# Gathering coded weights: GpSimd's program without its loop, with resident codes, two row buffers and one store per tile

## The chip, the cores and the metric

The kernel runs on one core of a Trainium2 chip. The metric is the device time of one execution in microseconds (us).

## The reference

Two transformer layers on 1,024 tokens of width 512, float32, each residual sum followed by a layer norm. What matters here is the second of the four stages, a gated feed-forward whose three weight matrices are given as codes into a codebook of 8,192 entries of 8 numbers:

```python
def _L0_ffn_ref(x, codebook, idx_gate, idx_up, idx_down):
    def _dequant(codebook, idx):
        return codebook[idx].reshape(idx.shape[0], -1)
    Wg = _dequant(codebook, idx_gate)   # 1376 x 512 from 1376 x 64 codes
    Wu = _dequant(codebook, idx_up)     # 1376 x 512
    Wd = _dequant(codebook, idx_down)   # 512 x 1376
    g = jnp.einsum('bsh,ih->bsi', x, Wg)
    u = jnp.einsum('bsh,ih->bsi', x, Wu)
    h = jax.nn.silu(g) * u
    return jnp.einsum('bsi,hi->bsh', h, Wd)
...
x = _layernorm(x + _L0_attn_ref(x, ...))
x = _layernorm(x + _L0_ffn_ref(x, ...))
x = _layernorm(x + _L1_attn_ref(x, ...))
x = _layernorm(x + _L1_ffn_ref(x, ...))
```

## The kernel before

The four stages run one after the other as A (attention), B (coded feed-forward), C (attention with decay) and D (feed-forward with integer weights). Every engine has its own program, a list of functions in the order of the stages, and semaphores order them. Float32 products are made of three matmuls of rounded high and low parts (L417 to L419).

Stage B walks over 11 tiles of 128 rows of the gate and up matrices (the last has 96). The weights of a tile come in two ways. The whole gate part (64 columns of codes) and 48 or 56 of the 64 columns of the up part are gathered by GpSimd: one indirect DMA for each column of codes fetches 8 numbers for each of 128 rows (L811). The other up columns and all of down are picked by TensorE: it multiplies one-hot rows by the codebook (L1007), and VectorE masks and sums (L1286, L1294). `up_columns` gives 48 gathered columns for even tiles and 56 for odd ones, so a tile has 112 or 120 gathers, 1,272 in all.

GpSimd's program for this, `gather_gpsimd`, begins at the start of the kernel, while stage A runs on the other engines. Tile 0 stands ahead of a loop, tiles 1 to 8 are the loop's four turns of two tiles, and tiles 9 and 10 stand behind it. `codes_at` holds the codes of one tile and `gathered_rows` its rows, each with a gate half (k = 0) and an up half (k = 1). A half is gathered, and when eight more gathers have been issued in the other half, GpSimd waits for the first half's rows to land, stores them to a scratch tensor in HBM (`wdram`, L791) and loads the half's codes of the next tile (`load_idx`, L375). So each tile has two stores and two loads of codes, each pair standing between two gathers. A one-element addition (`pool_pace`, L809) stands ahead of the first gather of each half. The rows of the last tile are not stored; TensorE turns them straight from `gathered_rows`.

SyncE loads everything else. In `start_sync` it loads the codes of tile 0 (two DMAs) and then x; the weights of stage A follow on its queue. In stage B its function `load` brings, for each tile, the picked codes, waits for the tile's stores (`written`, L909) and for a free stage buffer, and loads the two halves from `wdram` into `stage[par]` (L921, L923). TensorE transposes them in `turn` (L981): the gate half of tile t+1 near the end of tile t's picking, the up half one round later; for the last tile it waits for the gathers themselves (L965), and turns the up half between the two halves of its own products, L1076 to L1081. TensorE, VectorE and ScalarE walk over the tiles in a loop of their own (`tiles`, L871), two tiles to a turn.

Of the kernel before, what the change touches and what calls it, by code (L numbers as in the profile page):

```python
# [15 lines left out]
F32 = mybir.dt.float32  # L16
# [9 lines left out]
P = 128  # L26
# [134 lines left out]
def build(nc, x, w_q, w_k, w_v, w_o, codebook, book_rows, idx, picked_idx, qkv_w, out_w, gate_w, norm_w, decay,  # L161
          wf_gate, wf_up, wf_down, scales, out, wdram, phases="ABCD"):
    ctx = ExitStack()
    with ctx:
# [13 lines left out]
        pool_pace = sb("pool_pace", [1, 2])  # L178
# [5 lines left out]
        codes_at = sb("codes_at", [P, 2, D // CODE], U32)  # L184
        gathered_rows = sb("gathered_rows", [P, 2, D])
# [185 lines left out]
        idx_loaded = [sem(f"idx_loaded{k}") for k in range(2)]  # L371
        first_idx_loaded = [sem(f"first_idx_loaded{k}") for k in range(2)]

        def load_idx(e, k, t, loaded):
            e.dma_start(codes_at[:, k, :].bitcast(I32), idx[bass.ts(t, 1), k, :, :].rearrange("a p c -> (a p) c")  # L375
                        ).then_inc(loaded[k], 16)

        def start_sync(e):
            if "B" in phases:

                load_idx(e, 0, 0, first_idx_loaded)
                load_idx(e, 1, 0, first_idx_loaded)
            e.dma_start(acc[:], x.rearrange("(t p) d -> p t d", p=P)).then_inc(x_loaded, 16)

# [393 lines left out]
        if "B" in phases:  # L778
            gathered = [sem(f"gathered{k}") for k in range(2)]
            written = [sem(f"written{k}") for k in range(2)]  # L780
            N_CODES = D // CODE
            paced = sem("paced")
            IN_FLIGHT = 8

            def gather_gpsimd(e):


                def write(k, t, par):
                    cols = N_CODES if k == 0 else up_columns(par)
                    e.wait_ge(gathered[k], 16 * ((t + 1) * N_CODES if k == 0 else gathered_up_to(t, par)))  # L790
                    e.dma_start(wdram[bass.ts(t * 2 + k, 1), :, 0:cols * CODE].rearrange("a p c -> (a p) c"),  # L791
                                gathered_rows[:, k, 0:cols * CODE]).then_inc(written[k], 16)

                def body(t, par, first, last):

                    m = FLAST if last else P
                    for k in range(2):
                        if not first:
                            e.wait_ge(paced, t * 2 + k)
                        if first:  # L800
                            e.wait_ge(first_idx_loaded[k], 16)
                        else:
                            e.wait_ge(idx_loaded[k], t * 16)
                        if not first:
                            e.wait_ge(written[k], t * 16)
                        for c in range(N_CODES if k == 0 else up_columns(par)):
                            if c == 0:

                                e.tensor_tensor(pool_pace[:, k:k + 1], eps[0:1, :], eps[0:1, :],  # L809
                                                ALU.add).then_inc(paced, 1)  # L810
                            e.indirect_dma_start(gathered_rows[0:m, k, c * CODE:(c + 1) * CODE], None, codebook,  # L811
                                                 bass.IndirectOffsetOnAxis(ap=codes_at[0:m, k, c:c + 1], axis=0)
                                                 ).then_inc(gathered[k], 16)
                            if c == IN_FLIGHT:

                                if k and not last:
                                    write(0, t, par)
                                    load_idx(e, 0, t + 1, idx_loaded)
                                elif not k and not first:
                                    write(1, t - 1, 1 - par)  # L820
                                    load_idx(e, 1, t, idx_loaded)
                body(0, 0, True, False)
                with e.Fori(0, (FT - 3) // 2) as i:
                    body(i * 2 + 1, 1, False, False)
                    body(i * 2 + 2, 0, False, False)
                body(FT - 2, 1, False, False)
                body(FT - 1, 0, False, True)

            engines["gpsimd"].append(gather_gpsimd)


        def mlp(name, ready, second_half, arena_left, coded):
# [58 lines left out]
            def sync(e):  # L891
                def load(t, par, m):
                    rows = t * P if isinstance(t, int) else e.snap(t * P)
                    tiles2 = t * 2
# [3 lines left out]
                    if coded:  # L898
                        if not is_int(t, 0):
                            e.wait_ge(pick["codes_ready"], now)  # L900
                        arena_left(e)
                        e.sem_inc(may_load, 1)
                        e.dma_start(codes_d.bitcast(I32), picked_idx[bass.ds(now, 1), :, :].rearrange("a p c -> (a p) c")
                                    ).then_inc(pick["codes_loaded"], 16)
                        if is_int(t, FT - 1):
                            return
                        for k in range(2):
                            e.wait_ge(written[k], whole_tiles)
                        e.sem_inc(may_load, 1)  # L909
# [9 lines left out]
                    if coded:  # L919
                        cols = up_columns(par) * CODE  # L920
                        e.dma_start(stage[par][:, 0, :], wdram[bass.ds(tiles2 if isinstance(t, int) else e.snap(tiles2), 1), :, :].rearrange("k p c -> (k p) c")  # L921
                                    ).then_inc(done, 16)
                        e.dma_start(stage[par][:, 1, 0:cols],  # L923
                                    wdram[bass.ds(tiles2 + 1 if isinstance(t, int) else e.snap(tiles2 + 1), 1), :, 0:cols].rearrange("k p c -> (k p) c")
                                    ).then_inc(done, 16)
                        return
# [11 lines left out]
            per_load = 32 if coded else 48  # L938
# [23 lines left out]
            def tensor(e):  # L962
                def turn(k, t, par, m):
# [13 lines left out]
                    for c in range(KB):  # L977
                        rows = (down_rows if k == 2 else gathered_rows[:, k, :] if is_int(t, FT - 1)
                                else stage[par][:, k, :])
                        src = rows[:, c * P:(c + 1) * P]  # L980
                        op = e.transpose(banks[T_BANK + (par + k) % 2][:, c * P:(c + 1) * P], src, identity[:])  # L981
# [224 lines left out]
            def vector(e):  # L1206
# [51 lines left out]
                def gather(t, par, lows=None):  # L1258
# [6 lines left out]
                    def picked_rows(q):  # L1265

                        if q >= up_rounds:
                            return down_rows[:, (q - up_rounds) * w:(q - up_rounds + 1) * w]
                        first = up_columns(par) * CODE + q * w
                        rows = gathered_rows[:, 1, :] if is_int(t, FT - 1) else stage[par][:, 1, :]  # L1270
                        return rows[:, first:first + w]
# [545 lines left out]
def host_arrays(inputs):  # L1817
# [10 lines left out]
    idx = np.stack([tiles_of_rows(a["L0_idx_gate"]), up], 1)  # L1828
# [43 lines left out]
```

## Time and profile before

| | us |
|---|---|
| median of three runs (lowest to highest) | 3079.09 (3076.49 to 3085.01) |
| profiled execution, its time | 3076.27 |
| profiled execution, its span | 3074.70 |
| TensorE busy | 2978.8 (97%) |
| VectorE busy | 1955.6 (64%) |
| GpSimd busy | 1559.3 (51%) |
| ScalarE busy | 1294.6 (42%) |
| the 1,272 gathers, busy | 1233.8 |

The span runs from the first to the last instruction. Busy time of GpSimd counts the issuing of its DMAs, since it makes their descriptors itself. PE is TensorE's matmul, PEld its weight load, DVE VectorE, ACT ScalarE, POOL GpSimd, and SPq SyncE's queue. Of each engine's idle time the profile says what ended it; "issue" means that it waited for nothing that the profile shows. PEclk is the clock granted to TensorE, 1.00 at its upper level of 2.4 GHz and 0.50 at 1.2 GHz.

### The profile page before, as it was taken

The numbers are of one execution on the slowest core, as the hardware profiler recorded it, in microseconds if no ns is written. First come the engines' busy times: TensorE is split into PE (matmuls) and PEld (weight loads), VectorE is DVE, ScalarE is ACT, GpSimd is POOL, SyncE is SP. The second block draws the span as 40 slices with busy tenths as digits, with TensorE's granted clock in tenths as the row PEclk, the third lists the DMA queues.
The fourth block names the chain that finished last, engine by engine and source line by source line (L and its number), as shares of the span: only waits on it lengthen the run. The fifth ranks groups of instructions, "written<-read, shape, count | busy, mean of one in ns | idle before, by whom it ended". The sixth has DMA issues, their size and how long they took to land.

```text
span 3074.7 us, 61824 instructions
## 1 busy us (share of the span) xinstructions
PE 2978.8 (97%) x22572; PEld 2576.9 (84%) x22572; DVE 1955.6 (64%) x4328; ACT 1294.6 (42%) x2412; POOL 1559.3 (51%) x1570
## 2 busy tenths in 40 slices
PE   7999999999799999999998999999999999999898
PEld 6888888888699999989996888888888888888686
DVE  5667666676577787878777455555555545555656
ACT  4445444454222222212222655555555555555322
POOL 7777777777777777777775222222222222221000
PEclk9999999999799999999999999999999999999899
DMA  3111111110101111100001111111111111110111
GB/s 87 42 41 27 41 21 40 41 20 11 21 16 16 19 16 16 16 15 10 16 5 36 42 41 41 41 41 41 53 49 41 41 41 41 41 41 28 52 51 35
DMA packets 161654, 102.44 MB, mean 33 GB/s; under 512 B 53584, under 2 KB 138832, under 8 KB 161488
## 3 DMA queue, kind: packets, MB, share of 16 engines
q1 hardware_dynamic: 118704, 89.52, 9.7%
q0 software_dynamic: 42784, 10.59, 3.5%
q8 instruction: 119, 1.95, 0.3%
q14 instruction: 47, 0.39, 0.0%
HBM read 93.15 MB, written 6.85 MB: 33 GB/s over the span
## 4 chain that ended last, share of the span: by engine, by line
PE 94%; DVE 4%; ACT 1%; issue 1%; DMA 0%; SPq 0%; DVEq 0%; ACTq 0%
PE bank L417 24%; PE bank L418 24%; PE bank L419 23%; PE bank L1007 18%; PE bank L578 2%; PE bank L996 1%; PE bank L1472 1%; DVE acc L1190 1%; DVE stats L258 0%; DVE plain_code L1286 0%; DVE x_lo L248 0%; DVE bf_code L1278 0%; PE bank L331 0%; ACT plain_a L647 0%; PE bank L981 0%
## 5 line engine op out<-in xcount | busy, mean ns | idle before, releaser
L811 POOL DMA_INDIRECT gathered_rows<-in_codebook_dram,codes_at x1272 | 1233.8, 970 | 384.3 <-issue 380.5
L1007 PE MATMUL bank<-bf_code 128*128 128x128 bf16 x10080 | 599.4, 219 | 2.8 <-DVE bf_code L1278 1.6
L1007 PEld LDWEIGHTS bank<-bf_code 128*128 128x128 bf16 x10080 | 571.4, 98 | 17.1 <-issue 13.3
L1742 POOL TENSOR_TENSOR rounded_c<-plain_c,rounded_c 128x512 fp32r<-128x512 f32 x128 | 174.4, 1363 | 637.5 <-ACT rounded_c L1551 637.4
L417 PE MATMUL bank<-x_hi,rounded_c 128*128 128x512 f32 x1024 | 413.9, 404 | 5.7 <-ACT plain_c L1572 2.8
L419 PE MATMUL bank<-x_hi,rounded_c 128*128 128x512 f32 x1024 | 405.3, 396 | 0.0
L418 PE MATMUL bank<-x_lo,rounded_c 128*128 128x512 f32 x1024 | 405.0, 396 | 0.0
L1146 ACT ACTIVATE fp_code<-bank 128x512 f16<-128x512 f32 x210 | 125.3, 597 | 511.8 <-PE bank L996 511.8
L1648 DVE TENSOR_TENSOR plain_c<-plain_c,bank 128x512 f32<-128x512 f32 x256 | 175.0, 684 | 234.2 <-PE bank L419 234.2
L417 PE MATMUL bank<-rounded_a 128*128 128x512 f32 (+3 forms) x768 | 274.8, 358 | 10.6 <-DVE rounded_a L749 8.1
L418 PE MATMUL bank<-rounded_a 128*128 128x512 f32 (+3 forms) x768 | 267.1, 348 | 0.0
L419 PE MATMUL bank<-rounded_a 128*128 128x512 f32 (+3 forms) x768 | 266.7, 347 | 0.0
L417 PE MATMUL bank<-rounded_c 128*128 128x512 f32 (+3 forms) x768 | 262.2, 341 | 3.8 <-issue 1.6
L418 PE MATMUL bank<-rounded_c 128*128 128x512 f32 (+3 forms) x768 | 264.9, 345 | 0.0
L419 PE MATMUL bank<-rounded_c 128*128 128x512 f32 (+3 forms) x768 | 264.4, 344 | 0.0
L1278 DVE TENSOR_SCALAR bf_code<-fp_code,row_number 128x512 bf16<-128x512 f16 x840 | 258.9, 370 | 3.2 <-ACT fp_code L1146 2.3
L1656 DVE TENSOR_TENSOR rounded_c<-plain_c,rounded_c 128x512 fp32r<-128x512 f32 x128 | 88.1, 688 | 230.5 <-ACT rounded_c L1579 230.5
L419 PEld LDWEIGHTS bank<-x_hi,rounded_c 128*128 128x128 f32 x1024 | 192.7, 188 | 46.2
L417 PEld LDWEIGHTS bank<-x_hi,rounded_c 128*128 128x128 f32 x1024 | 193.0, 189 | 45.7 <-DVE x_lo L248 6.3
L418 PEld LDWEIGHTS bank<-x_lo,rounded_c 128*128 128x128 f32 x1024 | 193.2, 189 | 40.0
L1572 ACT ACT_TABLE_LOAD x128 | 164.2, 1283 | 108.3 <-PE bank L419 107.1
L1753 POOL TENSOR_TENSOR plain_c<-plain_c 128x512 f32<-128x512 f32 x64 | 83.0, 1297 | 241.4 <-ACT plain_c L1599 240.0
(145 smaller groups left out, 5687.6 us busy)
## 6 DMA issues: line engine op xcount, KB each, us to landing
plain_c<-in_qkv_w_dram SPq DMA_DIRECT2D x96, 256.0 KB, 3.3
gathered_rows<-in_codebook_dram,codes_at POOLq DMA_INDIRECT x1272
plain_a<-in_w_q_dram SPq DMA_DIRECT2D x8, 1024.0 KB
plain_a<-in_w_o_dram SPq DMA_DIRECT2D x8, 1024.0 KB
plain_c<-in_gate_w_dram SPq DMA_DIRECT2D x32, 256.0 KB, 2.7
plain_c<-in_out_w_dram SPq DMA_DIRECT2D x32, 256.0 KB, 2.6
plain_c<-in_decay_dram SPq DMA_DIRECT2D x32, 256.0 KB, 2.7
coded_weights_dram<-gathered_rows POOLq DMA_DIRECT2D x10, 256.0 KB, 2.4
```

Of the source, the lines that this page charges most:

```text
L417: e.matmul(out_ap, l_hi, r_hi, start=start, stop=False)
L418: e.matmul(out_ap, l_hi, r_lo, start=False, stop=False)
L419: return e.matmul(out_ap, l_lo, r_hi, start=False, stop=stop)
L811: e.indirect_dma_start(gathered_rows[0:m, k, c * CODE:(c + 1) * CODE], None, codebook, bass.IndirectOffsetOnAxis(ap=codes_at[0:m, k, c:c + ...
L1007: op = e.matmul(banks[G_BANK + q % 2][:, g * P:(g + 1) * P], row_hot[:, q % 2, b, g * P:(g + 1) * P], part[:, b, :], start=(b == 0 and n = ...
L1146: e.activation(spread[:, q % 2, :], banks[U_BANK + q % 2][:], ACT.Copy).then_inc(pick["spread_copied"], 1)
L1278: op = e.tensor_scalar(row_hot[:, q % 2, b, :], spread[:, q % 2, :], row_number[:, b:b + 1], None, ALU.is_equal)
L1572: e.activation(dst, banks[U + i % 2][:], ACT.Sigmoid if k == "g" else ACT.Silu).then_inc(c["unit_out"], 1)
L1648: e.tensor_tensor(proj[:, t, :], proj[:, t, :], banks[bank][:], ALU.add).then_inc(c["o_added"], 1)
L1656: e.tensor_tensor(lo, whole[k], hi.bitcast(F32), ALU.subtract).then_inc(c["part_ready"], 1)
L1742: e.tensor_tensor(c_lo[k], c_stage[k], c_hi[k].bitcast(F32), ALU.subtract).then_inc(c_ready[k], 1)
L1753: e.tensor_tensor(sum_sq[:, p, :], sum_sq[:, p, :], square, ALU.add).then_inc(c["sq_done"], 1)
```

## The change

- The codes of all 11 tiles stay in SBUF: `codes_at` grows from 512 to 5,632 bytes a partition, and the host lays the codes out by partition. SyncE loads tile 0's in one DMA ahead of x, and those of the other ten tiles (640 KB) in one DMA behind x and ahead of the weights of stage A. GpSimd loads no codes.
- `gathered_rows` has two buffers of both halves, used by the tile's parity (4,096 to 8,192 bytes a partition).
- A tile is stored once, gate and up columns side by side (896 or 960 numbers a row), behind the ninth gather of the next tile. Before tile t's first gather GpSimd waits for the store of tile t-2. SyncE loads a tile in one DMA.
- The loop and the one-element additions are gone: 11 tiles are written out.
- How many columns are gathered and how many are picked is as before.

```diff
@@ -175,14 +175,13 @@
         pace = sb("pace", [1, 1])
-        pool_pace = sb("pool_pace", [1, 2])
         scale_sb = sb("scale_sb", [P, 3])
...
         entry_number = sb("entry_number", [P, LO])
-        codes_at = sb("codes_at", [P, 2, D // CODE], U32)
-        gathered_rows = sb("gathered_rows", [P, 2, D])
+        codes_at = sb("codes_at", [P, FT, 2, D // CODE], U32)
+        gathered_rows = sb("gathered_rows", [P, 2, 2, D])
         stats = sb("stats", [P, TILES, 6])
@@ -368,19 +367,14 @@
-        idx_loaded = [sem(f"idx_loaded{k}") for k in range(2)]
-        first_idx_loaded = [sem(f"first_idx_loaded{k}") for k in range(2)]
-
-        def load_idx(e, k, t, loaded):
-            e.dma_start(codes_at[:, k, :].bitcast(I32), idx[bass.ts(t, 1), k, :, :].rearrange("a p c -> (a p) c")
-                        ).then_inc(loaded[k], 16)
+        first_idx_loaded, idx_loaded = sem("first_idx_loaded"), sem("idx_loaded")
...
             if "B" in phases:
-
-                load_idx(e, 0, 0, first_idx_loaded)
-                load_idx(e, 1, 0, first_idx_loaded)
+                e.dma_start(codes_at[:, 0, :, :].bitcast(I32), idx[:, 0, :, :]).then_inc(first_idx_loaded, 16)
             e.dma_start(acc[:], x.rearrange("(t p) d -> p t d", p=P)).then_inc(x_loaded, 16)
+            if "B" in phases:
+                e.dma_start(codes_at[:, 1:FT, :, :].bitcast(I32), idx[:, 1:FT, :, :]).then_inc(idx_loaded, 16)
@@ -777,54 +771,42 @@
             gathered = [sem(f"gathered{k}") for k in range(2)]
-            written = [sem(f"written{k}") for k in range(2)]
+            written = sem("written")
             N_CODES = D // CODE
-            paced = sem("paced")
             IN_FLIGHT = 8
...
+            def written_columns(par):
+
+                return (N_CODES + up_columns(par)) * CODE
+
             def gather_gpsimd(e):
...
-                def write(k, t, par):
-                    cols = N_CODES if k == 0 else up_columns(par)
-                    e.wait_ge(gathered[k], 16 * ((t + 1) * N_CODES if k == 0 else gathered_up_to(t, par)))
-                    e.dma_start(wdram[bass.ts(t * 2 + k, 1), :, 0:cols * CODE].rearrange("a p c -> (a p) c"),
-                                gathered_rows[:, k, 0:cols * CODE]).then_inc(written[k], 16)
-
-                def body(t, par, first, last):
-
-                    m = FLAST if last else P
+                def write(t):
+                    n = written_columns(t % 2)
+                    e.wait_ge(gathered[0], 16 * (t + 1) * N_CODES)
+                    e.wait_ge(gathered[1], 16 * gathered_up_to(t, t % 2))
+                    e.dma_start(wdram[t, :, 0:n], gathered_rows[:, t % 2, :, :].rearrange("p k c -> p (k c)")[:, 0:n]
+                                ).then_inc(written, 16)
+
+                def tile(t):
+                    m = FLAST if t == FT - 1 else P
+                    if t == 0:
+                        e.wait_ge(first_idx_loaded, 16)
+                    if t == 1:
+                        e.wait_ge(idx_loaded, 16)
+                    if t >= 2:
+                        e.wait_ge(written, (t - 1) * 16)
                     for k in range(2):
-                        if not first:
-                            e.wait_ge(paced, t * 2 + k)
-                        if first:
-                            e.wait_ge(first_idx_loaded[k], 16)
-                        else:
-                            e.wait_ge(idx_loaded[k], t * 16)
-                        if not first:
-                            e.wait_ge(written[k], t * 16)
-                        for c in range(N_CODES if k == 0 else up_columns(par)):
-                            if c == 0:
-
-                                e.tensor_tensor(pool_pace[:, k:k + 1], eps[0:1, :], eps[0:1, :],
-                                                ALU.add).then_inc(paced, 1)
-                            e.indirect_dma_start(gathered_rows[0:m, k, c * CODE:(c + 1) * CODE], None, codebook,
-                                                 bass.IndirectOffsetOnAxis(ap=codes_at[0:m, k, c:c + 1], axis=0)
+                        for c in range(N_CODES if k == 0 else up_columns(t % 2)):
+                            e.indirect_dma_start(gathered_rows[0:m, t % 2, k, c * CODE:(c + 1) * CODE], None, codebook,
+                                                 bass.IndirectOffsetOnAxis(ap=codes_at[0:m, t, k, c:c + 1], axis=0)
                                                  ).then_inc(gathered[k], 16)
-                            if c == IN_FLIGHT:
-
-                                if k and not last:
-                                    write(0, t, par)
-                                    load_idx(e, 0, t + 1, idx_loaded)
-                                elif not k and not first:
-                                    write(1, t - 1, 1 - par)
-                                    load_idx(e, 1, t, idx_loaded)
-                body(0, 0, True, False)
-                with e.Fori(0, (FT - 3) // 2) as i:
-                    body(i * 2 + 1, 1, False, False)
-                    body(i * 2 + 2, 0, False, False)
-                body(FT - 2, 1, False, False)
-                body(FT - 1, 0, False, True)
+                            if k == 0 and c == IN_FLIGHT and t > 0:
+                                write(t - 1)
+
+                for t in range(FT):
+                    tile(t)
@@ -891,7 +873,6 @@
-                    tiles2 = t * 2
@@ -904,8 +885,7 @@
                             return
-                        for k in range(2):
-                            e.wait_ge(written[k], whole_tiles)
+                        e.wait_ge(written, whole_tiles)
                         e.sem_inc(may_load, 1)
@@ -917,12 +897,9 @@
                     if coded:
-                        cols = up_columns(par) * CODE
-                        e.dma_start(stage[par][:, 0, :], wdram[bass.ds(tiles2 if isinstance(t, int) else e.snap(tiles2), 1), :, :].rearrange("k p c -> (k p) c")
-                                    ).then_inc(done, 16)
-                        e.dma_start(stage[par][:, 1, 0:cols],
-                                    wdram[bass.ds(tiles2 + 1 if isinstance(t, int) else e.snap(tiles2 + 1), 1), :, 0:cols].rearrange("k p c -> (k p) c")
-                                    ).then_inc(done, 16)
+                        n = written_columns(par)
+                        e.dma_start(stage[par].rearrange("p k c -> p (k c)")[:, 0:n],
+                                    wdram[bass.ds(now, 1), :, 0:n].rearrange("a p c -> (a p) c")).then_inc(done, 16)
                         return
@@ -935,7 +912,7 @@
-            per_load = 32 if coded else 48
+            per_load = 16 if coded else 48
@@ -975,7 +952,7 @@
-                        rows = (down_rows if k == 2 else gathered_rows[:, k, :] if is_int(t, FT - 1)
+                        rows = (down_rows if k == 2 else gathered_rows[:, t % 2, k, :] if is_int(t, FT - 1)
@@ -1267,7 +1244,7 @@
-                        rows = gathered_rows[:, 1, :] if is_int(t, FT - 1) else stage[par][:, 1, :]
+                        rows = gathered_rows[:, t % 2, 1, :] if is_int(t, FT - 1) else stage[par][:, 1, :]
@@ -1825,7 +1802,7 @@
-    idx = np.stack([tiles_of_rows(a["L0_idx_gate"]), up], 1)
+    idx = np.stack([tiles_of_rows(a["L0_idx_gate"]), up], 1).transpose(2, 0, 1, 3)
@@ -1865,7 +1842,7 @@
-    weights = nc.dram_tensor("coded_weights_dram", (2 * (FT - 1), P, D), F32, kind="Internal").ap()
+    weights = nc.dram_tensor("coded_weights_dram", (FT - 1, P, 2 * D), F32, kind="Internal").ap()
```

## Rows read from the trace of the kernel before

**Rows 1.** The page: busy us by engine; the chain that ended last, by engine.

```profile
PE 2978.8 (97%) x22572; PEld 2576.9 (84%) x22572; DVE 1955.6 (64%) x4328; ACT 1294.6 (42%) x2412; POOL 1559.3 (51%) x1570
...
PE 94%; DVE 4%; ACT 1%; issue 1%; DMA 0%; SPq 0%; DVEq 0%; ACTq 0%
```

**Rows 2.** Stretches: length, busy us and instructions by engine, PEclk, DMA share, GB/s.

```profile
807.00:1664.00 857.00, 825.96 (x11866) 771.06 (x11865) 668.34 (x1514) 177.01 (x299) 645.29 (x687) 0.99 0.10 15
```

**Rows 3.** Groups on POOL: count, busy us, mean ns, idle before and its releaser.

```profile
L811 POOL DMA_INDIRECT gathered_rows<-in_codebook_dram,codes_at x1272 | 1233.8, 970 | 384.3 <-issue 380.5 <-DMA gathered_rows<-in_codebook_dram,codes_at 3.7
...
L791 POOL DMA_DIRECT2D coded_weights_dram<-gathered_rows x20 | 12.0, 602 | 0.0
L375 POOL DMA_DIRECT2D codes_at<-in_idx_dram x20 | 11.4, 572 | 0.0
L809 POOL TENSOR_TENSOR pool_pace<-eps 1x1 f32<-1x1 f32 x22 | 5.5, 250 | 0.4
```

**Rows 4.** Waits of PE, 807 to 1664: total us, times, longest us.

```profile
PE bank L331 <- DVE acc L271: 9.4, 2, 4.8
```

**Rows 5.** Waits of SyncE's queue.

```profile
SPq L909 <- DMA coded_weights_dram<-gathered_rows: 127.4, 2, 105.3
```

**Rows 6.** Timeline, SyncE and PE: start us, us, instruction, idle before and releaser.

```profile
1524.59 0.43 SPq L923 DMA_DIRECT2D plain_code<-coded_weights_dram  x1
...
1559.76 0.60 PE L981 MATMUL bank<-identity,plain_code 128*128 128x128 f32 x4
```

**Rows 7.** Timeline, POOL and PE, the turn of the last tile's up half.

```profile
1649.58 0.91 POOL L811 DMA_INDIRECT gathered_rows<-in_codebook_dram,codes_at  x1 [0.30 <-issue]
...
1653.74 0.39 PE L419 MATMUL bank<-x_hi,rounded_code 128*96 128x512 f32 x1
...
1653.97 0.60 PE L981 MATMUL bank<-identity,gathered_rows 128*128 128x128 f32 x4
```

**Rows 8.** Timeline, POOL, a store and a load of codes in tile 9.

```profile
1448.50 0.94 POOL L811 DMA_INDIRECT gathered_rows<-in_codebook_dram,codes_at  x1 [0.30 <-issue]
1449.45 0.59 POOL L791 DMA_DIRECT2D coded_weights_dram<-gathered_rows  x1
1450.04 0.57 POOL L375 DMA_DIRECT2D codes_at<-in_idx_dram  x1
1450.91 1.00 POOL L811 DMA_INDIRECT gathered_rows<-in_codebook_dram,codes_at  x1 [0.30 <-issue]
```

**Rows 9.** Timeline, POOL: end of tile 2, starts of tiles 3 and 4.

```profile
448.36 0.94 POOL L811 DMA_INDIRECT gathered_rows<-in_codebook_dram,codes_at  x1 [0.30 <-issue]
...
449.66 0.96 POOL L811 DMA_INDIRECT gathered_rows<-in_codebook_dram,codes_at  x1 [0.15 <-issue]
...
608.50 0.96 POOL L811 DMA_INDIRECT gathered_rows<-in_codebook_dram,codes_at  x1 [0.15 <-issue]
```

**Rows 10.** Timeline, POOL, a gather of tile 0, ahead of the loop.

```profile
80.32 0.94 POOL L811 DMA_INDIRECT gathered_rows<-in_codebook_dram,codes_at  x1 [0.30 <-issue]
```

**Rows 11.** Timeline, DVE, where its loop over tiles turns.

```profile
1342.69 0.31 DVE L1246 TENSOR_SCALAR plain_code<-plain_code 128x80 int32<-128x80 int32 x1 [2.15 <-issue]
```

**Rows 12.** Timeline, SyncE's queue at the start.

```profile
1.00 0.86 SPq L375 DMA_DIRECT2D codes_at<-in_idx_dram  x2
1.92 0.43 SPq L383 DMA_DIRECT2D acc<-in_x_dram  x1
```

**Rows 13.** Timeline, PE and ACT at the start.

```profile
10.62 5.72 PE L331 MATMUL bank<-identity,acc 128*128 128x128 f32 x32 [10.62 <-DMA acc<-in_x_dram]
...
16.90 3.25 ACT L615 ACTIVATE rounded_a<-plain_a 128x512 fp32r<-128x512 f32 x6
```

**Rows 14.** Stretches at the start, columns as in rows 2.

```profile
14.00:16.00 2.00, 2.00 (x17) 1.89 (x16) 1.76 (x3) 1.67 (x5) 1.40 (x2) 1.00 1.08 368
16.00:18.00 2.00, 0.34 (x4) 0.10 (x1) 2.00 (x4) 2.00 (x6) 1.69 (x2) 1.00 0.70 221
```

**Rows 15.** A stretch at the end of stage A, columns as in rows 2.

```profile
784.00:800.00 16.00, 12.21 (x38) 9.53 (x39) 4.62 (x10) 3.35 (x5) 12.07 (x13) 0.57 0.06 4
```

## The prediction

> **What bounds the kernel now.** The page's first part and its chain come first [rows 1]: TensorE (PE) is busy 97% of the span, and 94% of the chain that ended last is PE. GpSimd (POOL) is busy 51%, and the chain names it nowhere. The table by stage [rows 2] shows the coded feed-forward stage, on which the change bears: PE 826 us and POOL 645 us of 857 us. The groups [rows 3] show what it is: 1,272 gathers of 0.970 us with 0.30 us of "issue" before nearly every one, and beside them 20 stores, 20 loads of codes and 22 one-element additions.
>
> So the question is who waits for POOL. In the waits of PE in the coded stage [rows 4] (the longest of eight stands there) no row names a gather or the scratch tensor; the eight sum to some 31 us, all put down to VectorE or to issue. In the waits of SyncE's queue [rows 5] the scratch tensor is named, 127.4 us in two waits, but SyncE only loads ahead: its last load of gathered rows goes out at 1524.59, and PE turns that tile at 1559.76 [rows 6], some 35 us later. One place is left, the last tile, which PE reads straight from GpSimd's buffer. POOL's last gather starts at 1649.58 and takes 0.91, so it ends at 1650.49; PE starts the turn that needs it at 1653.97, 0.23 us behind its matmul of 1653.74 [rows 7]. That is the pitch of its other matmuls there (1653.51 to 1653.74), so PE did not wait. The gather program is in time by at most 3.25 us less the landing, which the trace does not show for a gather.
>
> **The change on POOL's own chain.** Where a store and a load of codes stand between two gathers, [rows 8] show a gap of 0.59 + 0.57 + 0.30 us where it is otherwise 0.30, and the next gather takes 1.00 in place of 0.94. Removed are:
> - 20 loads of codes, 11.4 us by their group [rows 3];
> - 10 of 20 stores, half of 12.0 us: 6.0;
> - 10 of the 20 interruptions: 10 x 0.06 = 0.6;
> - 22 one-element additions. Around one the gap between gathers is 0.36 in place of 0.30 (448.36 + 0.94 to 449.66) [rows 9]: 22 x 0.06 = 1.3. All that they are busy is 5.5 us [rows 3], so 1.3 to 5.5; I take the common row.
>
> Together 11.4 + 6.0 + 0.6 + 1.3 = 19.3 us: the last gather should end near 1631 and not at 1650.5.
>
> Two prices are not in the trace. A store now has rows of 3,584 or 3,840 bytes; the nearest are stores of 192, 224 and 256 KB with rows of up to 2,048 bytes, whose mean is 602 ns together [rows 3]. I take 0.60; the lower end is no gain on it, the upper is double, since two old stores carry the same bytes: 10 x 0.60 = 6 us more, and the end at 1637. The other is the gather without the loop. Tiles 0, 9 and 10 were outside the loop already: a gather of tile 0 [rows 10] and one of tile 9 (1448.50) [rows 8] have 0.94 and 0.30 as the one at 448.36 inside the loop has [rows 9], and the last tile, with 96 rows, 0.91 [rows 7]. So writing the loop out gives nothing and costs nothing on a gather.
>
> The Trainium skill ("Runtime: NRT & Kernel Launch", Instruction fetch mechanics) says that a taken branch can force an instruction fetch before execution goes on, and that straight code is preferred for it. On VectorE, where its loop over tiles turns, a row shows such a gap, 2.15 us of "issue" before L1246 [rows 11]; on GpSimd the boundary at 449.66 is a turn of its loop too and shows 0.36 in place of 0.30 [rows 9]. By the rule POOL would win 3 x 2.15 = 6.5 us more, by its own row 0.2, which is in the sum already. Neither reaches the end of the kernel.
>
> **What of this reaches the end.** The 19.3 us lie beside PE, which does not wait for them: 0. Behind the turn of the last tile the next late thing is PE's own order, unchanged. New waits stand at three places on POOL. Before tile t (t >= 2) it waits for the store of tile t-2, issued most of a tile (some 130 us) before. Before the store of a tile it waits for both halves' gathers, with the next tile's gathers queued behind; nine gathers (11 us) have gone by since the last of them. Before tile 1 it waits for the remaining codes, loaded in the first 20 us, while tile 1 begins at 147. All cost 0. If that cover were gone, each would push the gathers, and the end only when more than about 20 us had come together. SyncE's wait for a tile's store ends with the store about 17 to 20 us earlier at tile 9; one load takes the place of two, with the 35 us to spare named above.
>
> **What moves at the start.** SyncE's queue begins with two loads of codes, 0.86 us from 1.00, and x is issued at 1.92 [rows 12]. With one load in front x goes out about 0.46 us earlier, and everything starts on x: PE's first transposes wait for it 10.6 us [rows 13], and ScalarE and VectorE follow on them. I take 0.4 us, from 0 (if the one issue takes as long as the two) to 0.46, and it lasts to the end, because the attention behind is bound by PE. Against it stand the remaining codes, 10 tiles of 64 KB, 640 KB, now in front of all first weights on the same queue. At the 368 GB/s of 14 to 16 us [rows 14] they take 1.8 us; less the 0.46 the weights land 1.3 us later. The burst now ends between 16 and 18 us; its last MB (w_o) needs 2.9 us at that rate, so w_q is there by about 14.5, and by about 16 after the change. ScalarE takes the six parts of k, v and q from 16.90, without a wait, and q from its third part on [rows 13]; w_o is not needed for tens of us. So 0; if the cover were gone, 1.3 us at most.
>
> **The sum.** -0.4 (x) + 0 (GpSimd) + 0 (codes). The profiled execution took 3076.27 us (span 3074.70 and 1.57 around it) and would take 3075.9. The median of the three runs shown is 2.8 us above it; the same step on it gives 3079.09 - 0.4 = 3078.7. The three runs lie within 3076.5 and 3085.0, so about 0.3% (9.2 us) is what a measurement of this kernel can tell from no change.
>
> **Rivals.**
> - *The gather program becomes the bound (slower).* Written out, it could run slower where it was a loop, and PE would wait at the turn of the last tile. A gather and its gap take (1233.8 + 384.3) / 1272 = 1.272 us [rows 3]. The 19.3 us are used up at 19.3 / 1272 = 0.015 more, 1.287; above that (and the margin of at most 3 us) it decides. Tile 3 is the slowest in the trace: (608.50 - 449.66 - 2 x 1.17 - 0.1) / 120 = 1.303 [rows 9]. If all went so, the last would end 1272 x 0.031 - 19.3 = 20 us later than now, and less the margin the time would be about 3079 + 17 = 3096. For it: tile 3 did run so. Against: tiles 0 and 9 as straight code, at 1.25 a gather. Chance 0.05.
> - *PE does wait for the gathers, in executions that are not profiled (faster).* The margin is at most 3 us. If the gathers were late in the median run, its 2.8 us over the profiled one would be such a wait, and it would go: 3079.09 - 2.8 - 0.4 = 3075.9. If all 8.7 us between the slowest run and the profiled one were, the gain in that run would be as much. For it: the narrow margin. Against: the rows show no wait. Chance 0.12.
> - *The codes delay the weights.* +1.3 at most: 3080.4. Chance 0.05.
> - *The granted clock falls otherwise.* From 784 to 800 us, at the end of the attention, its mean is 0.57, the lower of its two levels (1.2 of 2.4 GHz) for most of the time, in a stretch where PE is busy 12.2 of 16 us [rows 15]. At the upper level up to 16 x 0.43 = 6.9 us of it would go. A start moved by 0.4 us could save or repeat such a dip: 3072 or 3086. Chance 0.06, half to each side.
> - *The change doesn't do what it says*, for instance if the one store is as dear as two and a load: the same time, 3079. Chance 0.02.
>
> **How the numbers follow.** The forecast has 0.70: 3078.7, by itself 3076 to 3082 from the spread of runs. The range of 3073 to 3085 leaves out the slow gathers (0.05) and most of the clock cases (0.06). Same is 0.70 + 0.05 + 0.02 + 0.11 of the waiting case + 0.02 of the clock = 0.90. Faster by over 0.3% needs the waiting case at its largest together with the start (0.01), or a dip saved and more (0.03): 0.04. Slower is the gather program (0.05) and a repeated dip with more (0.01): 0.06.
>
> **What the profile of after would show.** 1,272 gathers, 10 stores, no load of codes on GpSimd; the last gather ending near 1631; PE's turn of the last tile at 1653.5, again 0.23 behind the matmul ahead of it; x landing near 10.2; PE waiting nowhere for weights before 25 us. The prediction would be wrong if PE's waits name gathered rows, if the gaps between gathers grow, or if PE's busy time in a stage changes.

## The result, and the profile after

| us | before | after |
|---|---|---|
| median (lowest to highest) | 3079.24 (3076.49 to 3085.01) | 3055.29 (3048.93 to 3063.75) |
| profiled execution, its time | 3076.27 | 3063.75 |
| profiled execution, its span | 3074.70 | 3061.6 |

The ratio is 0.9924, with a 95% interval of 0.9908 to 0.9940: some 24 us faster. The forecast was 3078.7 and no change.

The page of after answers to [rows 1]: TensorE is still busy 97% of the span and has the same share of the chain that ended last, so the kernel is bound as it was, by an engine whose instructions the change doesn't touch.

```profile
PE 2965.5 (97%) x22572; PEld 2588.0 (85%) x22572; DVE 1956.9 (64%) x4328; ACT 1294.7 (42%) x2412; POOL 1529.6 (50%) x1518
...
PE 94%; DVE 4%; ACT 1%; issue 1%; DMA 0%; SPq 0%; DVEq 0%; ACTq 0%
```

Where did the time go? Two instructions of VectorE mark the stages in the timeline: the line that splits codes runs once for each tile, from near the start of stage B to the start of its last tile, and a line that rounds the low part of the output runs through nearly all of stage C. The rows give their count, three durations in ns, and the start of the first and the last. Before:

```profile
L1246 DVE TENSOR_SCALAR plain_code<-plain_code x11: 191/193/422, 828.4 to 1565.0; 128x80 int32<-128x80 int32 x11
...
L1720 DVE TENSOR_TENSOR rounded_c<-plain_c,rounded_c x32: 691/693/695, 1714.9 to 2841.3; 128x512 fp32r<-128x512 f32 x32
```

After:

```profile
L1223 DVE TENSOR_SCALAR plain_code<-plain_code x11: 192/193/255, 830.0 to 1568.5; 128x80 int32<-128x80 int32 x11
...
L1697 DVE TENSOR_TENSOR rounded_c<-plain_c,rounded_c x32: 691/692/693, 1721.2 to 2831.7; 128x512 fp32r<-128x512 f32 x32
```

From its first mark to its last, stage B, the only one in which the gathered rows are used, takes 736.6 us before and 738.5 after. Between its marks stage C takes 1126.4 before and 1110.5 after: 15.9 us are gained where GpSimd gathers nothing in either kernel. So the gain is no saved gather.

In stage C TensorE's record is full before and after. The rows are a stretch of 1,030 us in both (columns as in rows 2). Before:

```profile
1750.00:2780.00 1030.00, 1030.00 (x4984) 862.34 (x4983) 537.28 (x937) 604.29 (x937) 255.99 (x197) 1.00 0.15 44
```

After:

```profile
18.00:82.00 64.00, 54.73 (x252) 46.53 (x253) 35.02 (x101) 24.81 (x63) 48.58 (x51) 0.87 0.16 30
...
1750.00:2780.00 1030.00, 1030.00 (x5059) 875.69 (x5059) 543.81 (x946) 611.64 (x947) 261.73 (x202) 1.00 0.15 44
```

The granted clock is 1.00 in both, no time is idle, and 5,059 matmuls pass where 4,984 did, 1.5% more. Each matmul takes less time. The first row of after tells most of why its profiled span is not shorter still: the clock granted between 18 and 82 us was 0.87 of the upper level, where another execution of the same kernel (the first experiment) had 1.00 and a span of 3049.2. Of the 12.4 us between the two spans 8.5 lie ahead of stage B's first mark.

The timeline of TensorE shows the matmuls one by one. Before:

```profile
2000.17 0.39 PE L417 MATMUL bank<-x_hi,rounded_c 128*128 128x512 f32 x1
2000.40 0.39 PE L418 MATMUL bank<-x_lo,rounded_c 128*128 128x512 f32 x1
2000.63 0.40 PE L419 MATMUL bank<-x_hi,rounded_c 128*128 128x512 f32 x1
...
2002.73 0.40 PE L419 MATMUL bank<-x_hi,rounded_c 128*128 128x512 f32 x1
2002.96 0.39 PE L417 MATMUL bank<-rounded_c 128*128 128x512 f32 x1
```

And the changed kernel, from its execution in the first experiment:

```profile
2001.58 0.40 PE L412 MATMUL bank<-x_lo,rounded_c 128*128 128x512 f32 x1
2001.81 0.39 PE L413 MATMUL bank<-x_hi,rounded_c 128*128 128x512 f32 x1
...
2002.72 0.39 PE L411 MATMUL bank<-x_hi,rounded_c 128*128 128x512 f32 x1
```

Before, twelve matmuls take 2002.96 - 2000.17 = 2.79 us, 0.2325 each; after, five take 2002.72 - 2001.58 = 1.14, 0.228 each. Over the whole stretch, from a product with `x_hi` to the one with `x_lo` behind it, the mean distance of starts is 0.2329 us before and 0.2275 after, without the steps above 0.25 us: one in eight in both kernels, about 0.30 long, behind a product of fewer columns. It is called the pitch below. Stage C has 3 x 1,024 products of `x_hi` or `x_lo` with `rounded_c`; 3,072 x 0.0054 = 16.6 us, about what the stage lost.

### The profile page after: what moved, and what is told of

Same layout as the page of the kernel before. It is cut to its first block, busy times and chain, and to the rows that moved or that the text cites. A ratio compares the mean times of both kernels' runs of the same rounds, so it can differ in the third digit from the quotient of the medians.

```text
span 3061.6 us, 61620 instructions
## 1 busy us (share of the span) xinstructions
PE 2965.5 (97%) x22572; PEld 2588.0 (85%) x22572; DVE 1956.9 (64%) x4328; ACT 1294.7 (42%) x2412; POOL 1529.6 (50%) x1518
## 4 chain that ended last, share of the span: by engine, by line
PE 94%; DVE 4%; ACT 1%; issue 1%; DMA 0%; SPq 0%; DVEq 0%; ACTq 0%
PE bank L411 24%; PE bank L413 23%; PE bank L412 23%; PE bank L984 18%; PE bank L572 2%; PE bank L973 1%; PE bank L1449 1%; DVE acc L1167 1%; DVE stats L257 0%; PE bank L330 0%; DVE plain_code L1263 0%; DVE bf_code L1255 0%; ACT plain_a L641 0%; DVE x_lo L247 0%; PE bank L958 0%
## 5 line engine op out<-in xcount | busy, mean ns | idle before, releaser
L802 POOL DMA_INDIRECT gathered_rows<-in_codebook_dram,codes_at x1272 | 1227.6, 965 | 393.2 <-issue 392.1
```

The lines of the kernel that those rows point to most:

```text
L802: e.indirect_dma_start(gathered_rows[0:m, t % 2, k, c * CODE:(c + 1) * CODE], None, codebook, bass.IndirectOffsetOnAxis(ap=codes_at[0:m, t ...
```

## The experiments

What could make TensorE faster without touching it? Either the new gather program (fewer instructions and transfers beside TensorE), or a side effect that the diff doesn't name: where tensors lie in SBUF. Tensors are laid one behind the other, each padded to a multiple of 32 bytes a partition. `codes_at` grew by 5,120 bytes, `gathered_rows` by 4,096, and `pool_pace` took 32 bytes away, so all working arrays behind them (`rounded_a`, `rounded_code`, `rounded_c` and the others begin at one address) moved by 9,184 bytes, from 73,376 to 82,560. `x_hi` (32,896) and `x_lo` (16,384 behind it) lie ahead and stayed. In the matmuls above TensorE streams x and loads its weights from a working array. In the expectations G is the gather program as the cause, C chance, and L the layout: the arrays' own address must be a multiple of 64 bytes (L64 below) or of 128 (L128), or stand 128 beyond a multiple of 256 (L256). D is the distance from x to the arrays.

All runs in one table. "Distance" is from `x_hi` to the working arrays, modulo 256 bytes; "matmuls" is the record of the stretch from 1750 to 2780 us; "pitch" as above; ratios are to the kernel before on the same chip, with their 95% intervals.

| run | base | distance | median us | ratio | matmuls | pitch us |
|---|---|---|---|---|---|---|
| before | | 32 | 3079.24 | | 4984 | 0.2329 |
| e1 | after | 0 | 3054.33 | 0.9917 (0.9903 to 0.9931) | 5061 | 0.2275 |
| e2 | after | 32 | 3080.36 | 1.0003 (0.9993 to 1.0014) | 4987 | 0.2329 |
| e3 | before | 64 | 3081.54 | 1.0008 (0.9998 to 1.0017) | 4974 | 0.2338 |
| e4 | before | 96 | 3085.82 | 1.0020 (1.0011 to 1.0030) | 4967 | 0.2331 |
| e5 | before | 128 | 3083.82 | 1.0011 (1.0002 to 1.0021) | 4988 | 0.2315 |
| e6 | after | 64 | 3084.76 | 1.0018 (1.0006 to 1.0030) | 4973 | 0.2338 |
| e7 | after | 0 | 3059.96 | 0.9942 (0.9927 to 0.9958) | 5058 | 0.2275 |
| e8 | after | 96 | 3089.10 | 1.0028 (1.0015 to 1.0041) | 4965 | 0.2331 |
| e9 | before | 0 | 3053.90 | 0.9917 (0.9902 to 0.9933) | 5059 | 0.2275 |
| e10 | before | 0 | 3053.32 | 0.9910 (0.9895 to 0.9926) | 5060 | 0.2275 |
| e11 | after | 0 | 3056.92 | 0.9911 (0.9896 to 0.9927) | 5060 | 0.2275 |
| e12 | after | 128, `x_lo` 0 | 3066.02 | 0.9939 (0.9917 to 0.9961) | 5021 | 0.2310 |

**The changed kernel again, and the same kernel with its arrays 32 bytes further (e1, e2).** The first is the changed kernel as it stands.

> The changed kernel as it is, timed again beside the kernel before. Theory L (layout): the working arrays (what feeds TensorE) moved by 9,184 bytes in each partition, because the new buffers and the dropped 8-byte tensor stand ahead of them, from 32 beyond a multiple of 64 bytes to a multiple of 64; TensorE's products of x with a weight then take 0.228 us in place of 0.233, and that is the gain: about 3055 again, some 24 us under before. Theory G (GpSimd): the gain is the gather program's, which ends 21 us earlier: also 3055. Theory C (chance, another chip or another granted clock): no gain on the same chip, 3075 to 3082.

The second puts an unused tensor ahead of the working arrays:

```diff
+        arena_pad = sb("arena_pad", [P, 8])
```

> The changed kernel with an unused tensor of 32 bytes a partition ahead of the working arrays, so that they stand 32 beyond a multiple of 64 again; gather program, codes and stores as changed. Theory L: the gain is gone, 3076 to 3080, and the products of x with a weight take 0.233 us again. Theory G: 3055, as the changed kernel. Theory C: as before.

The gain came again in the first (0.9917), and 32 unused bytes took all of it away (1.0003). The marks of the first:

```profile
L1223 DVE TENSOR_SCALAR plain_code<-plain_code x11: 192/193/385, 821.5 to 1559.5; 128x80 int32<-128x80 int32 x11
...
L1697 DVE TENSOR_TENSOR rounded_c<-plain_c,rounded_c x32: 691/692/693, 1710.9 to 2821.3; 128x512 fp32r<-128x512 f32 x32
```

Its span is 25.5 us shorter than that of before (3049.2 against 3074.7), at a granted clock of 1.00 between 18 and 82 us in both. 6.9 us of it lie ahead of the first mark (821.5 against 828.4), 16.0 in stage C, and 5.5 behind its last mark; B and the stretch behind it take 1.4 and 1.5 more (738.0 against 736.6, 151.4 against 149.9). The stretch from 1750 to 2780 us, first run:

```profile
1750.00:2780.00 1030.00, 1030.00 (x5061) 875.77 (x5060) 545.25 (x951) 611.57 (x948) 260.17 (x201) 1.00 0.15 44
```

With the 32 bytes:

```profile
1750.00:2780.00 1030.00, 1030.00 (x4987) 862.57 (x4985) 536.73 (x937) 605.34 (x939) 260.18 (x200) 1.00 0.15 43
```

GpSimd, VectorE and ScalarE run the same programs in both; TensorE goes back to its rate of before. The second kernel is also the change with the placement of before put right, modulo 256 bytes: it has the whole gather program of the change and the time of before. So the gather program is worth nothing that these runs can tell: the interval goes from 0.07% faster to 0.14% slower.

**Which placement (e3 to e5)?** The arrays of before were shifted by 32, 64 and 96 bytes (`[P, 8]`, `[P, 16]` and `[P, 24]` in the same line), so that their own address became a multiple of 64 and of 128 bytes, as it is after.

```diff
+        arena_pad = sb("arena_pad", [P, 16])
```

> The kernel before with the same unused 32 bytes, so that its working arrays stand at a multiple of 64; nothing else changed. Theory L: nearly the whole gain, 3054 to 3060, with products of x of 0.228 us. Theory G: 3079, as before. Theory C: 3079.

> The kernel before with an unused 64 bytes: its working arrays move, but stand 32 beyond a multiple of 64 as they did. Theory L with a period of 64 bytes: 3079, as before. If any move of the arrays helped (another period, or the distance to other arrays), it would be faster, 3055 to 3070. Theories G and C: 3079.

> The kernel before with an unused 96 bytes ahead of the working arrays: they stand at a multiple of 128 bytes; GpSimd's program as before. So far only the changed kernel, with its arrays at a multiple of 128 (and 128 beyond one of 256), was fast, and 32, 64 and 96 beyond were slow. Theory L128: nearly the whole gain with no other part of the change, 3053 to 3058, products of x 0.228 us. Theory L256 (128 beyond a multiple of 256, as x itself stands): no gain, 3078 to 3086, since these arrays are at a multiple of 256. Theory G+L (the placement helps only together with the new gather program): no gain.

All three were no faster than before. The third has its arrays at a multiple of 128, as after has, and yet its stretch shows the old rate:

```profile
1750.00:2780.00 1030.00, 1030.00 (x4988) 864.68 (x4987) 538.02 (x938) 605.14 (x938) 256.15 (x198) 1.00 0.15 44
```

L64 and L128 fall. What was left: the arrays' distance to x, their address modulo something larger, or the layout together with the new gather program.

**The arrays of the changed kernel 64 bytes further (e6).** `arena_pad` of `[P, 16]` in after.

> The changed kernel with an unused 64 bytes: arrays at 64 beyond a multiple of 128. Theory L128 or L256: no gain, 3078 to 3084. If a multiple of 64 is enough together with the new program: 3055.

1.0018, and the pitch (0.2338) is that of e3, which has the old gather program and the same distance, to the fourth digit.

**Moving x too (e7, e8).** In the first of the next two x and the arrays move together by 32 bytes, so every address changes by 32 and no distance does; in the second the arrays move 96 further.

```diff
+        x_pad = sb("x_pad", [P, 8])
         x_hi = sb("x_hi", [P, KB, TOK], F32R)
```

> The changed kernel with an unused 32 bytes ahead of x's high and low parts, so that x and the working arrays both stand 32 beyond a multiple of 128, their distance as in the changed kernel. If what counts is the distance between what TensorE loads as weights and what it streams: fast, about 3055. If each read by itself wants a multiple of 128: no gain or a loss, 3080 to 3095.

> The changed kernel with x 32 beyond a multiple of 128 and the working arrays at a multiple of 128. If the streamed operand (x) matters: products of x slow again, 0.233 us, while the products inside the working arrays stay fast: 3068 to 3080. If only the loaded operand (the working arrays) matters: 3055. If the distance matters: 3080.

The first kept the rate of after:

```profile
1750.00:2780.00 1030.00, 1030.00 (x5058) 875.73 (x5057) 544.65 (x950) 611.79 (x948) 258.16 (x199) 1.00 0.15 44
```

Its arrays lie at an address (82,592) at which they lost the gain in e2, where x had not moved. So an address by itself decides nothing; the distance does. The second, with x where e7 has it and at distance 96, lost the gain, with the rate (4,965) and pitch of e4. Its arrays lie at a multiple of 128, and x at a multiple of 32 alone. That e7 is some 6 us slower than e1 at the same rate in stage C isn't explained; between 18 and 82 us its granted clock was 0.97.

**The gain without the change (e9 to e11).** The kernel before, with nothing but unused bytes, 480 and 224 a partition, which bring the distance to 40,960 and 40,704, both multiples of 256 and the first of 512 too; and after with 512 more (50,176). The line of the second:

```diff
+        arena_pad = sb("arena_pad", [P, 56])
```

> The kernel before with an unused 480 bytes ahead of the working arrays, so that their distance to x's high part is 40,960 bytes, a multiple of 512 as in the changed kernel (49,664) and in the one with both moved; GpSimd's program as before. Theory D (what counts is the distance between the loaded and the streamed operand, with a period of 512 or 256): the whole gain but for the start, 3053 to 3058, products of x 0.228 us. Theory G+D (the distance helps only together with the new gather program): 3080.

> The kernel before with an unused 224 bytes: distance 40,704, a multiple of 256 but not of 512. Theory D with period 256: 3053 to 3058. With period 512: 3078 to 3086, products of x 0.232 to 0.233 us.

> The changed kernel with an unused 512 bytes: distance 50,176, a multiple of 1,024 where the changed kernel's is an odd multiple of 512. Theory D with period 512: 3055, as the changed kernel. A longer period: another time, and the products of x away from 0.228 us.

The two of before have the whole gain, 0.9917 and 0.9910, with the old gather program in it. The stretch with 480 bytes:

```profile
1750.00:2780.00 1030.00, 1030.00 (x5059) 875.61 (x5058) 544.73 (x952) 611.24 (x948) 257.96 (x199) 1.00 0.15 44
```

With 224 bytes, and this kernel's gathers (columns as in rows 3):

```profile
1750.00:2780.00 1030.00, 1030.00 (x5060) 875.79 (x5060) 545.02 (x951) 611.21 (x949) 259.86 (x201) 1.00 0.15 44
...
L812 POOL DMA_INDIRECT gathered_rows<-in_codebook_dram,codes_at x1272 | 1231.9, 969 | 384.3 <-issue 379.9 <-DMA gathered_rows<-in_codebook_dram,codes_at 4.3
```

Its gathers cost what they cost in [rows 3], and it has the time of after: 3053.3 against 3054.3. A period of 512 falls with it too. One line does what the change did, and no run was clearly faster.

**One part of x only (e12).** 128 bytes between `x_hi` and `x_lo` put the arrays 128 off from `x_hi` and 0 from `x_lo`, modulo 256.

```diff
         x_hi = sb("x_hi", [P, KB, TOK], F32R)
+        x_pad = sb("x_pad", [P, 32])
         x_lo = sb("x_lo", [P, KB, TOK], F32R)
```

> The changed kernel with an unused 128 bytes between x's high and low parts: the working arrays then stand 128 beyond a multiple of 256 from the high part and at a multiple of 256 from the low part. Theory D for each product by itself: products that stream x's high part slow, 0.2325 us as in e5, those of the low part fast, 0.2276; two thirds of the loss, about 3072. If the distance to the high part alone decided for all: 3082. If one aligned pair were enough: 3055.

It measured 3066.02, between the two groups and 6 us faster than expected:

```profile
1750.00:2780.00 1030.00, 1030.00 (x5021) 868.58 (x5019) 540.76 (x942) 607.20 (x942) 258.20 (x200) 1.00 0.15 44
```

From `x_hi` to `x_lo` the pitch is 0.2310 and from `x_lo` to `x_hi` 0.2291, where after has 0.2275 and 0.2276 and the kernel at distance 128 (e5) 0.2315 and 0.2317. In e7 all that lies between x and the arrays had moved with them; here only `x_hi`, and what lies ahead of it, stands otherwise to all the rest, and some half of stage C's gain is gone (5,021 matmuls, between 5,061 and 4,988). So the place of x itself counts, and not only that of the tensors between. The products of `x_lo` were expected to stay at 0.2276, and didn't. So the distance counts product by product only roughly; a start-to-start time spans one product's streaming and the next one's weight load, which would blur it, but no run takes these apart.

## Why the prediction was wrong

The step that failed is the sum, and in it a term that isn't there. It counted x, GpSimd and codes, and let TensorE's own 22,572 matmuls take what they took. The growth of `codes_at` and `gathered_rows` stands in the list of changes and got no price, although it moves the operands of nearly every float32 matmul. The missing term is about -26 us: 3080.36 with the arrays 32 bytes off against 3054.33 (e2, e1), with no other difference between the programs (the profiled spans of e2 and after differ by 21.1: 3082.7 and 3061.6). By the marks, e2's stage C is that of before:

```profile
L1224 DVE TENSOR_SCALAR plain_code<-plain_code x11: 191/193/251, 835.4 to 1572.9; 128x80 int32<-128x80 int32 x11
...
L1698 DVE TENSOR_TENSOR rounded_c<-plain_c,rounded_c x32: 691/693/694, 1725.7 to 2852.1; 128x512 fp32r<-128x512 f32 x32
```

Stage C is 1126.4 against 1110.5 in after, 15.9 us; the time up to the first mark, stage A above all, is 835.4 against 830.0, 5.4 us, the clock granted between 18 and 82 us being 0.87 in both. Stage B, 737.5 against 738.5, gains nothing: most of its matmuls are of one-hot rows, 10,080 of 128x128 in bf16, and 528 are products of x. Those have the shorter pitch too (0.2290 against 0.2329 in e2); that would be some 2 us, which the marks don't show. In all profiled executions B takes 735.0 to 736.6 with the old gather program (six) and 736.3 to 740.8 with the new (eight), so the new program saves nothing there.

The sign by which it would be wrong was named, "if PE's busy time in a stage changes", and it came: over the whole kernel PE is busy 2965.5 us and not 2978.8, and in the stretch of equal length it shows as more matmuls. No rival had it. Nearest was the granted clock with 3072, and that moved the other way in after's profiled execution (0.87 against 1.00 at the start). The other points:

- *GpSimd's chain, 19.3 us shorter.* Right: 21.0. The last gather was to end near 1631 and ends at 1628.53 + 0.92 = 1629.45; of after, timeline of GpSimd, with the store of tile 9 and the last gather:

```profile
1500.48 0.91 POOL L802 DMA_INDIRECT gathered_rows<-in_codebook_dram,codes_at  x1 [0.30 <-issue]
1501.39 0.58 POOL L789 DMA_DIRECT2D coded_weights_dram<-gathered_rows  x1
1502.28 0.94 POOL L802 DMA_INDIRECT gathered_rows<-in_codebook_dram,codes_at  x1 [0.30 <-issue]
...
1628.53 0.92 POOL L802 DMA_INDIRECT gathered_rows<-in_codebook_dram,codes_at  x1 [0.30 <-issue]
```

  The store took 0.58, and behind it stand the 0.30 of every gather and no load of codes, as the term has it.
- *The store's price, 0.60 from a range of 0.60 to 1.20.* Right: ten of 588 ns, though each carries the bytes of two old ones, in the groups of after:

```profile
L802 POOL DMA_INDIRECT gathered_rows<-in_codebook_dram,codes_at x1272 | 1227.6, 965 | 393.2 <-issue 392.1 <-DMA gathered_rows<-in_codebook_dram,codes_at 0.9 <-DMA codes_at<-in_idx_dram 0.3
...
L789 POOL DMA_DIRECT2D coded_weights_dram<-gathered_rows x10 | 5.9, 588 | 0.0
```

- *Gathers outside a loop cost the same.* Right within 2.7 us of 1,618: busy and idle together are 1227.6 + 393.2 = 1620.8, against 1233.8 + 384.3 = 1618.1 [rows 3]. So the rival of slow gathers fell, and the additions gave more than the 1.3 us taken: 5.9 us of busy and idle time went, of which the wider gaps took 2.7 back. The branch rule of the Trainium skill ("Runtime: NRT & Kernel Launch", Instruction fetch mechanics), weighed in the prediction, brought GpSimd nothing visible here.
- *All of it is hidden.* Right, and shown by e2 against before: the whole shorter gather program, and 1.0003. PE turns the last tile's up half at the pitch of its other matmuls, without a wait, as in [rows 7]; it is not the 1653.5 foreseen, since stage A and the tiles of B took 1.6 and 1.9 us more in this execution:

```profile
1656.96 0.39 PE L413 MATMUL bank<-x_hi,rounded_code 128*96 128x512 f32 x1
1657.19 0.49 PE L958 MATMUL bank<-identity,gathered_rows 128*128 128x128 f32 x3
```

  The last gather now ends 27.7 us ahead and not 3.5. The rival that gathers hold PE up in other executions falls with it: e2's median is not clearly below that of before on the same chip (3080.36 against 3080.72). SyncE's last load of gathered rows goes out at 1504.52, 20 us earlier than in [rows 6], as said.
- *x 0.46 us earlier.* Right in size. The codes of tile 0 are one load of 0.39 where two took 0.86 [rows 12], x follows 0.45 us behind the start and not 0.92, and PE waits for x till 9.98 and not 10.62 [rows 13]:

```profile
0.76 0.39 SPq L374 DMA_DIRECT2D codes_at<-in_idx_dram  x1
1.21 0.42 SPq L375 DMA_DIRECT2D acc<-in_x_dram  x1
...
9.98 6.17 PE L330 MATMUL bank<-identity,acc 128*128 128x128 f32 x32 [9.98 <-DMA acc<-in_x_dram]
```

  Of these 0.64 us 0.24 are SyncE's earlier start. Whether the 0.40 reaches the end can't be told: it is 0.01%. The sum took the 1.57 us around the span to stay; they are 2.1 in all eight profiled executions with the new program and 1.6 in the six with the old, so 0.5 us came where the sum had none. No run shows why.
- *The codes delay no weights.* Right as far as PE shows it: the first projection begins at 18.57 and ahead of it names VectorE's rounding alone, with 2.4 us, where before it was 2.5.

## What to carry to other kernels

A change of a buffer's size is also a change of the address of everything behind it; list the operands that move, and compare a change with the old placement restored by padding before its gain is put down to what it was made for. Where one engine is full in before and after and the time still changes, count its instructions in a stretch of equal length and equal granted clock: a rate that changed in a stage which the change doesn't touch points to something shared by all stages. Here 224 unused bytes a partition are worth 27 us.

## What was not expected of the hardware

A 128x128 by 128x512 float32 matmul followed by the next has a pitch of 0.2275 us where the distance from the streamed x to the array that the weights are loaded from is a multiple of 256 bytes (five placements, with either gather program), and 0.2315 to 0.2338 at distances of 32, 64, 96 and 128: 2% to 3% of the pitch, and 0.6% to 0.9% of the kernel. The addresses themselves can change (e7, e11) without a loss. At an equal distance the old and the new gather program, and other addresses, give the same pitch within 0.0001: 32 (before, e2), 64 (e3, e6) and 96 (e4, e8), and from `x_lo` to `x_hi` too. The Trainium skill ("TensorE: Matmul & The Clock Gate", Step-by-step: what each phase is for) gives TensorE two independent ports for reading SBUF, one for the streamed operand and one for the weights; in this case the pitch depends on where the two operands lie to each other, by up to 3%, so two independent ports are not the whole account of it.

Open are two things. What conflicts, and why at 256 bytes, no run shows; distances of 160 to 224 beyond a multiple weren't tried. And products whose operands both lie in the working arrays change too, from 0.2296 us before to 0.2272 after and 0.2312 in e12 (columns and steps as for the pitch), though their distance to each other stays. In e2 and e7 the arrays lie at the same addresses and only x, with what lies between, was moved; such products take 0.2297 and 0.2272. So they too hang on where x lies, which they don't read. An effect of the products of x around them would do that, and in before the step right behind such a product is the slow one in runs of six (0.2325, then 0.2267 to 0.2277); but at distance 96 (e4) the steps further in take 0.229 to 0.235, so it isn't the next step alone. A kernel of matmuls alone, with each pair of operands at a distance of its own, wasn't tried.
